# A graph attention and mixture kernel: the table stage's roots move from DVE to GpSimd, list steps come closer together, lists move in two pieces

## The chip, the cores and the metric

One core of one Trainium2 chip runs the whole kernel. The metric is the device time of one execution in microseconds (us). It is compared as the median of several executions. A row of the profile calls the engines PE (TensorE), DVE (VectorE), ACT (ScalarE), POOL (GpSimd) and SP (SyncE, which here only issues transfers).

## The reference

```python
# x: 12500 nodes x 256; src, dst: 212500 edges, sorted by dst, self loops included
def _layernorm(x): return (x - mean(x)) / sqrt(var(x) + 1e-5)
def gat_conv(x, src, dst, W, att_src, att_dst, bias, n):
    h = (x @ W).reshape(n, 4, 64)
    a_src, a_dst = (h * att_src).sum(-1), (h * att_dst).sum(-1)
    alpha = leaky_relu(a_src[src] + a_dst[dst])
    ...
h1 = relu(gat_conv(_layernorm(x), ...)); x = x + gat_conv(h1, ...)   # over the edge list, n = 12500
x = x + ffn(_layernorm(x)[None])[0]                                  # top 2 of 8 experts, layer norm at the end
```

For each destination node both convolutions take a softmax over its edges, and the weighted sum of h at their sources. In the kernel, setting the table of the first layer up is one task (layer norm of x, times W1 extended by the attention vectors), and preparing the edge lists is another: edges without their self loops, padded, in windows.

## The kernel before, in words

The kernel has four parts: the **table stage**, the two aggregation layers (gathers of table rows by GpSimd, segment sums on PE), and the FFN. The change lies in the table stage alone, the first 200 us.

The 12500 nodes are 100 blocks of 125 rows, in NT = 20 groups of TB = 5 blocks. Each group goes through the engines in this order, linked by semaphores:

- SP loads the rows of x (`load_x`, four buffers, semaphores `x_ok`), in two transfers of 112 and 13 partitions (`move_rows`).
- DVE takes the statistics of each block (`stat`, L1221), aggregates them (`moments`, L1226) and posts the negated means (`centres`, L1245, semaphore `x_mean`). It then takes 1/sqrt(var + eps) by a shift, a magic constant and three Newton steps: 12 chained instructions of 125x5 elements (`root_step`, L1232 to L1241), which are interleaved with four of the next group's five statistics; the semaphore `x_root` follows them.
- ACT subtracts the mean (`centre`, L930, semaphore `x_norm`), two blocks ahead of the block in hand; PE transposes the block (L678); ACT copies it out (L924); PE multiplies it with W1 (L694); ACT scales the product by the root on its way into `hout` (L946, semaphore `h_copied`). Only this last copy needs `x_root`.
- SP stores five blocks at a time into the table (`table<-hout`).

In the same stage DVE prepares the edge lists: 30 list steps (`list_step`, LIST_STEPS = 30), most of them one instruction over 125 x 1700 elements. A few are done behind each group. With the last one, the semaphore `s_list` lets SP store both lists to memory (`store_lists`, behind the table store of group LIST_AT) and then, when they have landed, load samples of them (`load_starts`, one group later). DVE works on the samples (`list_starts`, in group STARTS_AT - 1), PE takes the result ahead of block STARTS_AT x 5, DVE ends with `choose`. Then every engine branches, and GpSimd starts the first gather once the whole table is stored.

`Chain.link` makes an engine wait for its own last instruction. GpSimd has nothing to do in this stage besides constants at the start. Everything on one engine's queue runs in the order of the code.

Of the kernel before, what the change touches and what calls it, by code (L numbers as in the profile page):

```python
# [22 lines left out]
ALU = mybir.AluOpType  # L23
# [4 lines left out]
I32 = mybir.dt.int32  # L28
# [3 lines left out]
NBLK = 125  # L32
# [6 lines left out]
TB = 5  # L39
# [6 lines left out]
LN_EPS = 1e-5  # L46
RSQRT_MAGIC = float(0x5F3759DF)
TOP_K = 2
STARTS_AT = 19
LIST_AT = 16  # L50

# [48 lines left out]
def build(nc, x, src, dst, W1, as1, ad1, b1, W2, as2, ad2, b2, Wr, br, fW1, fb1, fW2, fb2, gamma, beta, out):  # L100
# [44 lines left out]
    with ExitStack() as ctx:  # L145
        def sb(name, shape, dt=F32):
            return ctx.enter_context(nc.sbuf_tensor(name, shape, dt))

        def sem(name):
            return ctx.enter_context(nc.semaphore(name))  # L150
# [67 lines left out]
        tab_stats = [stats_p[0:NBLK], sb("tab_stats", [NBLK, TB, 6])[:]]  # L218
        tab_mv = [mv_p[0:NBLK], sb("tab_mv", [NBLK, TB, 2])[:]]
        tab_centre = [sb(f"tab_centre{q}", [NBLK, TB]) for q in range(2)]  # L220
        stats, mv, rs, rs_i = stats_p[0:NBLK], mv_p[0:NBLK], rs_p[0:NBLK], rs_ip[0:NBLK]
# [99 lines left out]
        wait_here, g_rows_ok = sem("wait_here"), sem("g_rows_ok")  # L321
        dve_s, act_s = sem("dve_chain"), sem("act_chain")
        dve_agg_s, dve_general_s, dve_ffn_s, s_list = (sem(n) for n in (
# [71 lines left out]
        def _(sp):  # L395
            ch = Chain(sp, None)
            with nc.allow_non_contiguous_dma(reason="attention vectors and samples, one element a row"):
# [7 lines left out]
                load_x(1)  # L405
                sp.dma_start(dst_i[:, 0:EC], dst.rearrange("(p k) -> p k", p=ER)).then_inc(s_dst, 16)
                sp.dma_start(src_i, src.rearrange("(p k) -> p k", p=ER)).then_inc(s_dst, 16)
                sp.wait_ge(s_edge, 1)
# [22 lines left out]
                def store_lists():  # L431
                    sp.wait_ge(s_list, 1)
                    sp.dma_start(dpad[bass.ds(OV + 1, M)].rearrange("(p k) -> p k", p=ER), new_dst).then_inc(s_pad, 16)
                    sp.dma_start(spad[bass.ds(OV, M)].rearrange("(p k) -> p k", p=ER), new_src).then_inc(s_pad, 16)

                def load_starts():
                    sp.wait_ge(s_pad, 16 * 12)
                    sp.dma_start(firsts[:, 0, :], bass.AP(dpad.tensor, dpad.offset + (OV + 1), [[M, 1], [CE, NC]])).then_inc(s_firsts, 16)
                    sp.dma_start(firsts[:, 1, 1:NC], bass.AP(dpad.tensor, dpad.offset + CE, [[M, 1], [CE, NC - 1]])).then_inc(s_firsts, 16)
# [159 lines left out]
        def _(pool):  # L599
# [9 lines left out]
            nc.gpsimd.affine_select(out=ident[:], in_=ident[:], compare_op=ALU.not_equal, fill=1.0, base=0,  # L609
                                    pattern=[[-1, P]], channel_multiplier=1).then_inc(s_const, 1)  # L610

            pool.wait_ge(s_starts, 1)
# [489 lines left out]
        def _(dve):  # L1102
# [49 lines left out]
            def list_step(i):  # L1152

                if i == 0:
                    dve.wait_ge(s_dst, 48)
                    link(vec.tensor_tensor(pack_b, this, nxt, ALU.is_equal))
# [71 lines left out]

            def root_step(i, q):
                v, y, t, n = rs[:, 1, :], rs[:, 3 * q, :], rs[:, 2, :], rs_i[:, 0, :]  # L1230
                if i == 0:
                    return ch.do(vec.tensor_scalar(v, tab_mv[q][:, :, 1], LN_EPS, None, ALU.add))  # L1232
                if i == 1:
                    return ch.do(vec.tensor_scalar(n, v.bitcast(I32), 1, None, ALU.logical_shift_right))
                if i == 2:
                    return ch.do(vec.tensor_scalar(y.bitcast(I32), n, -1.0, RSQRT_MAGIC, ALU.mult, ALU.add))
                if i % 3 == 0:
                    return ch.do(vec.tensor_tensor(t, y, y, ALU.mult))
                if i % 3 == 1:
                    return ch.do(vec.scalar_tensor_tensor(t, t, -0.5, v, ALU.mult, ALU.mult))  # L1240
                return ch.do(vec.scalar_tensor_tensor(y, t, 1.5, y, ALU.add, ALU.mult))  # L1241

            def centres(g, c):
# [6 lines left out]
            centres(0, c)  # L1250
            extra = {STARTS_AT - 1: list_starts, NT - 1: choose}
            listed = 0
            for g in range(NT):
                q = g % 2
                if g >= 2:
                    dve.wait_ge(h_copied, (g - 1) * TB)
                for i in range(12):
                    if i % 3 == 0 and g < NT - 1:
                        m = stat(g + 1, i // 3)
                    ch.after(c)  # L1260
                    c = root_step(i, q)
                ch.after(c)
                dve.sem_inc(x_root, 1)
                if g < NT - 1:
                    done = ch.do(stat(g + 1, TB - 1))
                    if g >= 1:
                        dve.wait_ge(x_norm, g * TB)
                    c = moments(g + 1, done)
                    centres(g + 1, c)
                while g >= 1 and listed < min(LIST_STEPS, 2 * g + 1):  # L1270
                    list_step(listed)
                    listed += 1
                if g in extra:
                    extra[g]()
# [531 lines left out]
```

## Time and profile before

| what | value |
|---|---|
| median of 3 runs | 4984.45 us (4982.64 to 4987.95) |
| the profiled execution | 4993.79 us |
| its span, first to last instruction | 4991.9 us |
| PE, DVE, ACT, POOL busy | 3744.9, 3985.4, 1614.7, 3082.8 us |
| start of the first gather | 200.07 us |

The span is what the profile covers; the execution's own time is about 2 us longer. All times of rows are microseconds from the start of the span unless marked ns. Busy time is an average over the stages, so that what a change in one stage may do is read in that stage.

### The profile page before, as it was taken

How to read it: one execution, taken by the hardware profiler on the slowest of the kernel's cores; microseconds unless marked ns; L12 is line 12 of the kernel's file. 1: busy time of each engine (PE TensorE's matmuls, PEld its weight loads, DVE VectorE, ACT ScalarE, POOL GpSimd, SP SyncE). 2: the span in 40 equal slices, each digit the busy share in tenths (PEclk: the TensorE clock that was granted, in tenths of full speed). 3: DMA queues.
4: the chain of work that ended last, by engine and by line, in shares of the span. 5: the costliest groups of instructions: out<-in, count | busy, mean ns of one | idle time of the engine just before them, and what ended most of it. 6: DMA issues, size and time to landing. Idle time of an engine off the chain costs nothing.

```text
span 4991.9 us, 103646 instructions
## 1 busy us (share of the span) xinstructions
PE 3744.9 (75%) x26265; PEld 2950.3 (59%) x26265; DVE 3985.4 (80%) x19447; ACT 1614.7 (32%) x3330; POOL 3082.8 (62%) x3252
## 2 busy tenths in 40 slices
PE   6577777777777777775777777777677777779999
PEld 5455555555555555554555555555555555569998
DVE  7577777777777777776888888888888888967777
ACT  5433333333333333332222222222222222234444
POOL 0377777777777777766777777777777777600000
PEclk9788888888888888886777777777777677789999
DMA  5444444444444444444555555555555555533332
GB/s 172 123 124 124 123 124 122 125 124 122 124 124 122 124 124 123 124 111 112 141 146 138 139 141 139 142 138 142 138 140 140 134 141 139 135 91 85 96 94 75
DMA packets 400115, 629.75 MB, mean 126 GB/s; under 512 B 132895, under 2 KB 290065, under 8 KB 399757
## 3 DMA queue, kind: packets, MB, share of 16 engines
q0 software_dynamic: 155520, 438.15, 33.8%
q1 hardware_dynamic: 244253, 188.51, 13.5%
q14 instruction: 307, 2.51, 0.2%
q8 instruction: 35, 0.57, 0.0%
HBM read 541.28 MB, written 85.22 MB: 126 GB/s over the span
## 4 chain that ended last, share of the span: by engine, by line
DVE 25%; PE 22%; issue 22%; POOL 20%; DMA 7%; ACT 3%; DVEq 1%; SPq 0%; ACTq 0%; POOLq 0%
POOL G L632 20%; PE p_acc L791 7%; DMA G<-table,src_w 6%; PE p_acc L879 3%; PE p_st L875 3%; DVE G L1523 2%; DVE onehot_b L1321 2%; ACT hs L1002 2%; DVE x L1391 2%; DVE rs L1305 2%; PE p_st L718 2%; PE p_rows L758 2%; PE p_xt L879 1%; PE p_h L879 1%; DVE rB L1414 1%
## 5 line engine op out<-in xcount | busy, mean ns | idle before, releaser
L632 POOL DMA_INDIRECT G<-table,src_w x3240 | 3081.2, 951 | 1270.8 <-issue 1115.9
L791 PE MATMUL p_acc<-G,onehot 128*128 128x265 f32 x6480 | 2098.5, 485 | 161.2 <-DVE G L1523 159.1
L791 PEld LDWEIGHTS p_acc<-G,onehot 128*128 128x128 f32 x6480 | 1527.7, 245 | 518.4 <-DVE G L1523 163.5
L1523 DVE TENSOR_TENSOR G<-G,p_h 128x512 f32<-128x512 f32 x1728 | 1049.9, 645 | 16.7 <-DVE x L1391 10.9
L1321 DVE TENSOR_SCALAR onehot_b<-node_iota_b,dloc 128x128 bf16<-128x128 bf16 x3240 | 724.4, 270 | 0.1
L985 ACT COPY hT<-p_xt 128x256 f32<-128x256 f32 x216 | 80.4, 372 | 1870.3 <-PE p_xt L742 1870.3
L718 PE MATMUL p_st<-ident_b,onehot_b 128*128 128x128 bf16 x3240 | 313.2, 251 | 469.7 <-DVE onehot_b L1321 469.6
L718 PEld LDWEIGHTS p_st<-ident_b,onehot_b 128*128 128x128 bf16 x3240 | 224.4, 112 | 582.4 <-issue 319.3
L961 ACT COPY onehotT<-p_st 128x1024 bf16<-128x1024 bf16 (+1 forms) x432 | 412.0, 954 | 376.4 <-PE p_st L718 369.5
L729 PE MATMUL p_expand<-parts_q,onehotT 128*128 128x8 bf16 x9720 | 327.6, 169 | 249.1 <-ACT onehotT L961 248.8
L729 PEld LDWEIGHTS p_expand<-parts_q,onehotT 128*128 128x128 bf16 x9720 | 303.6, 103 | 273.2 <-ACT onehotT L961 268.3
L970 ACT CAST onehot<-onehot_b 128x1920 fp32r<-128x1920 bf16 x216 | 384.7, 1781 | 0.0
L1417 DVE COPY vF<-G 128x60 f32<-128x60 f32 x216 | 46.9, 217 | 422.0 <-DMA G<-table,src_w 371.2
L1002 ACT ACTIVATE hs<-hself,self_s 128x64 f32<-128x64 f32 x864 | 230.0, 336 | 33.4 <-ACT self_s L998 20.0
L994 ACT COPY hout<-p_h 128x264 f32<-128x264 f32 x108 | 40.8, 378 | 611.7 <-PE p_h L751 611.7
L758 PE MATMUL p_rows<-ident,rF 128*4 128x128 f32 x216 | 59.5, 276 | 226.1 <-DVEq L1432 225.5
L758 PEld LDWEIGHTS p_rows<-ident,rF 128*4 128x4 f32 x216 | 17.7, 82 | 305.9 <-DVEq L1432 304.6
L1723 DVE TENSOR_TENSOR hid_lo<-G,hid_hi 128x500 fp32r<-128x500 f32 x200 | 131.2, 677 | 68.7 <-ACT hid_hi L1071 58.2
L1374 DVE SCALAR_TENSOR_TENSOR num<-hs,p_acc 128x256 f32<-128x256 f32 x216 | 91.0, 421 | 104.7 <-ACT hs L1002 104.6
L1085 ACT ACTIVATE G<-p_st,eb 128x500 f32<-128x500 f32 x100 | 67.8, 678 | 279.6 <-PE p_st L875 273.9
L1413 DVE TENSOR_TENSOR_SCAN rF<-penF,vF 128x64 f32<-128x64 f32 x432 | 122.5, 284 | 0.1
L1391 DVE SCALAR_TENSOR_TENSOR x<-num,self_s,xres 128x64 f32<-128x64 f32 x432 | 94.8, 281 | 34.1 <-DVE xres L1379 34.1
(284 smaller groups left out, 6197.8 us busy)
## 6 DMA issues: line engine op xcount, KB each, us to landing
G<-table,src_w POOLq DMA_INDIRECT x3240
hself<-table SPq DMA_DIRECT2D x216, 132.0 KB, 2.2
table<-hout SPq DMA_DIRECT2D x108, 132.0 KB, 1.9
x_d<-x SPq DMA_DIRECT2D x108, 128.0 KB, 2.6
xn_d<-xn SPq DMA_DIRECT2D x108, 128.0 KB, 3.0
xT_d<-hT SPq DMA_DIRECT2D x108, 128.0 KB
xres<-in_x SPq DMA_DIRECT2D x107, 128.0 KB, 2.5
G<-xT_d SPq DMA_DIRECT2D x25, 500.0 KB, 6.6
```

The lines of the kernel that those rows point to most:

```text
L632: pool.indirect_dma_start(out=G[r][:, t, 0:HWX], out_offset=None, in_=tables[l], in_offset=bass.IndirectOffsetOnAxis(ap=src_w[q][:, t:t + ...
L718: m = pe.transpose(bankt[:, (t - lo) * P:(t - lo + 1) * P], onehot_b[q][:, t, :], ident_b[:])
L729: m = pe.matmul(p_expand[:, t * 8:t * 8 + 8], onehotT[:, t, :], parts_q[q][:, k, :], start=(k == 0), stop=(k == 2))
L758: m = pe.transpose(p_rows[0:HEADS, i * P:(i + 1) * P], a, ident[:])
L791: m = pe.matmul(p_acc[q][:, 0:GW], onehot[q][:, t, :], G[r][:, t, :], start=(t == 0), stop=(t == T - 1))
L879: return pe.matmul(obank[j][0:NBLK, 0:D], h[:, n, j * NBLK:(j + 1) * NBLK], w[:, n // FT, n % FT, :], start=first, stop=last)
L961: nc.scalar.copy(onehotT[:, lo:hi, :], p_stb[(gi + q * (NGROUPS_ST % 2)) % 2][:, 0:(hi - lo) * P].rearrange("p (t n) -> p t n", n=P)).then ...
L970: nc.scalar.copy(onehot_r[q], onehot_b[q][:]).then_inc(s["wide_ok"], 1)
L1002: m = nc.scalar.activation(hs[:, h * C:(h + 1) * C], hself[r][:, h * C:(h + 1) * C], ACT.Copy, scale=self_s[:, 3, h:h + 1])
L1321: m = vec.tensor_scalar(onehot_b[q][:, t, :], node_iota_b[:, :], dloc[:, t:t + 1], None, ALU.is_equal)
L1391: m = vec.scalar_tensor_tensor(res[:, hc], num[:, hc], self_s[:, 4, h:h + 1], more[:, hc], ALU.mult, ALU.add)
L1523: vec.tensor_tensor(hv, hv, p_weight[:, t0:t1, :].unsqueeze(3).to_broadcast([P, t1 - t0, HEADS, C]), ALU.mult).then_inc(s["prod_ok"], 1)
```

## The change

GpSimd takes the roots: var + eps, the power -0.5, and one Newton step, six chained instructions of 125x5 elements a group, each group as soon as its means are posted. DVE's `root_step` is gone, so is the interleaving. DVE now runs (5g)//2 + 2 - done list steps behind group g (two or three) in place of two; LIST_AT goes from 16 to 12 and STARTS_AT from 19 to 18, with `list_starts` in group 16 in place of 18. The transfers of whole lists (loads of dst and src, both list stores) are issued as 112 and 13 partitions each in place of 125.

```diff
-STARTS_AT = 19
-LIST_AT = 16
+STARTS_AT = 18
+LIST_AT = 12
...
-                sp.dma_start(dst_i[:, 0:EC], dst.rearrange("(p k) -> p k", p=ER)).then_inc(s_dst, 16)
-                sp.dma_start(src_i, src.rearrange("(p k) -> p k", p=ER)).then_inc(s_dst, 16)
+                move_rows(sp, dst_i[:, 0:EC], dst.rearrange("(p k) -> p k", p=ER), s_dst)
+                move_rows(sp, src_i, src.rearrange("(p k) -> p k", p=ER), s_dst)
...
-                    sp.dma_start(dpad[bass.ds(OV + 1, M)].rearrange("(p k) -> p k", p=ER), new_dst).then_inc(s_pad, 16)
-                    sp.dma_start(spad[bass.ds(OV, M)].rearrange("(p k) -> p k", p=ER), new_src).then_inc(s_pad, 16)
+                    move_rows(sp, dpad[bass.ds(OV + 1, M)].rearrange("(p k) -> p k", p=ER), new_dst, s_pad)
+                    move_rows(sp, spad[bass.ds(OV, M)].rearrange("(p k) -> p k", p=ER), new_src, s_pad)
...
-                    sp.wait_ge(s_pad, 16 * 12)
+                    sp.wait_ge(s_pad, 16 * 14)
...
+            ch = Chain(pool, pool_s)
+            gp = nc.gpsimd
+            ch.link(gp.memset(neg_half[:], -0.5))
+            for g in range(NT):
+                q = g % 2
+                v, y, t = rs[:, 1, :], rs[:, 3 * q, :], rs[:, 2, :]
+                pool.wait_ge(x_mean, g + 1)
+                if g >= 2:
+                    pool.wait_ge(h_copied, (g - 1) * TB)
+                ch.link(gp.tensor_scalar(v, tab_mv[q][:, :, 1], 1.0, LN_EPS, ALU.mult, ALU.add))
+                ch.link(gp.tensor_tensor(y, v, neg_half[:], ALU.pow))
+                ch.link(gp.tensor_tensor(t, y, y, ALU.mult))
+                ch.link(gp.tensor_tensor(t, t, v, ALU.mult))
+                ch.link(gp.tensor_scalar(t, t, -0.5, 1.5, ALU.mult, ALU.add))
+                gp.tensor_tensor(y, y, t, ALU.mult).then_inc(x_root, 1)
...
-            extra = {STARTS_AT - 1: list_starts, NT - 1: choose}
+            extra = {STARTS_AT - 2: list_starts, NT - 1: choose}
             listed = 0
             for g in range(NT):
-                q = g % 2
-                if g >= 2:
-                    dve.wait_ge(h_copied, (g - 1) * TB)
-                for i in range(12):
-                    if i % 3 == 0 and g < NT - 1:
-                        m = stat(g + 1, i // 3)
-                    ch.after(c)
-                    c = root_step(i, q)
-                ch.after(c)
-                dve.sem_inc(x_root, 1)
                 if g < NT - 1:
-                    done = ch.do(stat(g + 1, TB - 1))
+                    for j in range(TB):
+                        m = stat(g + 1, j)
+                    done = ch.do(m)
                     if g >= 1:
                         dve.wait_ge(x_norm, g * TB)
+                        dve.wait_ge(x_root, g)
                     c = moments(g + 1, done)
                     centres(g + 1, c)
-                while g >= 1 and listed < min(LIST_STEPS, 2 * g + 1):
+                while g >= 1 and listed < min(LIST_STEPS, (5 * g) // 2 + 2):
                     list_step(listed)
                     listed += 1
```

DVE before, the end of its work for group 1 and the first list steps (`rs` holds the roots, `xg` and `xng` the packed lists, `G` the edge lists and x):

```order
L1241 SCALAR_TENSOR_TENSOR rs<-rs 125x5
L1221 BN_STATS stats<-G 125x6
L1238 TENSOR_TENSOR rs<-rs 125x5
L1240 SCALAR_TENSOR_TENSOR rs<-rs 125x5
L1241 SCALAR_TENSOR_TENSOR rs<-rs 125x5
L1221 BN_STATS stats<-G 125x6
L1226 BN_AGGR mv<-stats 125x2 x5
L1245 TENSOR_SCALAR tab_centre<-mv 125x5
L1156 TENSOR_TENSOR xg<-G 125x1700
L1158 TENSOR_REDUCE kept<-xg 125x4
L1160 TENSOR_TENSOR xng<-G 125x1700
```

And with the change, at the same place (the line numbers are 17 higher for the same code, 3 for the centres):

```order
L1238 BN_STATS stats<-G 125x6 x5
L1243 BN_AGGR mv<-stats 125x2 x5
L1248 TENSOR_SCALAR tab_centre<-mv 125x5
L1173 TENSOR_TENSOR xg<-G 125x1700
L1175 TENSOR_REDUCE kept<-xg 125x4
L1177 TENSOR_TENSOR xng<-G 125x1700
L1179 SCALAR_TENSOR_TENSOR xng<-xng,G 125x1700
```

The roots between the statistics are gone, and a fourth list step stands behind group 1. On GpSimd, whose queue held the constants and then the gathers, one group of roots now reads (the first one; 20 such stand one behind the other ahead of the branch):

```order
L615 MEMSET neg_half 125x5
L622 TENSOR_SCALAR rs<-mv 125x5 [waits x_mean,pool_chain]
L623 TENSOR_TENSOR rs<-rs,neg_half 125x5 [waits pool_chain]
L624 TENSOR_TENSOR rs<-rs 125x5 [waits pool_chain]
L625 TENSOR_TENSOR rs<-rs 125x5 [waits pool_chain]
L626 TENSOR_SCALAR rs<-rs 125x5 [waits pool_chain]
L627 TENSOR_TENSOR rs<-rs 125x5 [waits pool_chain]
```

L623 is the power. The list store on SP's queue before, behind the store of group 16, where no more rows of x are loaded (`firsts` are the samples):

```order
L433 DMA dpad<-xng 125x1616
L434 DMA spad<-G 125x1616
L388 DMA table<-hout 112x1320
L389 DMA table<-hout 13x1320
L438 DMA firsts<-dpad 1x108x1
L439 DMA firsts<-dpad 1x107x1
```

With the change it stands behind the store of group 12, and the samples are followed by rows of x that are still to be loaded:

```order
L389 DMA dpad<-xng 112x1616
L390 DMA dpad<-xng 13x1616
L389 DMA spad<-G 112x1616
L390 DMA spad<-G 13x1616
L389 DMA G<-in_x 112x1280
L390 DMA G<-in_x 13x1280
L389 DMA table<-hout 112x1320
L390 DMA table<-hout 13x1320
L439 DMA firsts<-dpad 1x108x1
L440 DMA firsts<-dpad 1x107x1
L389 DMA G<-in_x 112x1280
L390 DMA G<-in_x 13x1280
```

## Rows read from the trace of the kernel before

**Rows 1.** In order of time, POOL: constants, then the first gathers.
```profile
0.87 0.10 POOL L602 MEMSET G<- 125x1 int32 x1
...
2.01 0.29 POOL L609 TENSOR_SCALAR_AFFINE_SELECT ident<-ident 128x128 f32<-128x128 f32 x1 [0.17 <-POOL rt L607]
...
200.07 1.10 POOL L632 DMA_INDIRECT G<-table,src_w  x1 [197.76 <-issue]
201.47 0.95 POOL L632 DMA_INDIRECT G<-table,src_w  x1 [0.31 <-issue]
202.72 0.95 POOL L632 DMA_INDIRECT G<-table,src_w  x1 [0.30 <-issue]
```

**Rows 2.** In order of time, SP's issues, and DVE's first use of the samples.
```profile
161.37 0.88 SPq L433 DMA_DIRECT2D dpad<-xng  x1
...
177.67 0.90 SPq L438 DMA_DIRECT2D firsts<-dpad  x1
...
181.23 0.06 DVE L1127 MEMSET firsts<- 1x1 f32 x1 [15.64 <-DMA firsts<-dpad]
...
194.44 0.33 SPq L388 DMA_DIRECT2D table<-hout  x1
```

**Rows 3.** Stretches: length, busy PE, PEld, DVE, ACT, POOL, clock, DMA share, GB/s.
```profile
16.00:30.00 14.00, 12.80 (x52) 9.56 (x51) 2.83 (x17) 7.79 (x22) 0.00 (x0) 1.00 0.50 159
...
33.50:172.80 139.30, 110.64 (x528) 80.41 (x528) 121.01 (x436) 99.73 (x269) 0.00 (x0) 0.98 0.54 166
```

**Rows 4.** Waits from 0 to 200 us: us in total, times, longest.
```profile
ACT hout L946 <- DVEq L1263: 36.0, 16, 5.0
...
ACT hT L924 <- PE p_xt L678: 14.1, 2, 13.6
...
DVE stats L1221 <- DMA G<-in_x: 11.0, 1, 11.0
```

**Rows 5.** In order of time, ACT, eight blocks without a wait: start, duration.
```profile
162.44 0.48 ACT L946 ACTIVATE hout<-p_h,rs 125x264 f32<-125x264 f32 x1
...
172.01 0.48 ACT L946 ACTIVATE hout<-p_h,rs 125x264 f32<-125x264 f32 x1
```

**Rows 6.** In order of time, ACT, blocks 2 to 5.
```profile
24.34 0.50 ACT L930 ACTIVATE G<-G,tab_centre 125x256 f32<-125x256 f32 x1
...
27.45 0.48 ACT L946 ACTIVATE hout<-p_h,rs 125x264 f32<-125x264 f32 x1
...
33.57 0.48 ACT L946 ACTIVATE hout<-p_expand,rs 125x264 f32<-125x264 f32 x1 [4.98 <-DVEq L1263]
```

**Rows 7.** In order of time, DVE, one group with its roots.
```profile
106.11 0.43 DVE L1221 BATCH_NORM_STATS2 tab_stats<-G 125x6 f32<-125x256 f32 x1
...
110.64 1.04 DVE L1187 TENSOR_SCALAR G<-xg 125x1700 int32<-125x1700 int32 x1
```

**Rows 8.** In order of time, DVE, group 0, whose roots come later.
```profile
12.36 1.73 DVE L1221 BATCH_NORM_STATS2 stats<-G 125x6 f32<-125x256 f32 x5
14.12 0.45 DVE L1226 BATCH_NORM_AGGREGATE mv<-stats 125x2 f32<-125x6 f32 x5
...
14.68 0.42 DVE L1221 BATCH_NORM_STATS2 tab_stats<-G 125x6 f32<-125x256 f32 x1
```

**Rows 9.** List steps by line, 0 to 205 us: busy us, mean ns, idle before.
```profile
L1189 DVE SCALAR_TENSOR_TENSOR xg<-G,xng 125x1700 int32<-125x1700 int32 x3 | 5.8, 1921 | 0.0
...
L1207 DVE TENSOR_TENSOR_SCAN xng<-G 125x1616 f32<-125x1616 f32 x1 | 3.5, 3517 | 0.0
...
L1187 DVE TENSOR_SCALAR G<-xng 125x1700 int32<-125x1700 int32 x3 | 3.1, 1048 | 0.1
...
L1191 DVE COPY_PREDICATED xg<-G,xng 125x1684 int32<-125x1684 int32 x1 | 2.1, 2109 | 0.0
```

**Rows 10.** The chain that ended last, its longest pieces up to 205 us: start, us.
```profile
11.70 18.46 DMA G<-in_x
...
162.29 15.36 DMA spad<-G
```

More of the change, by code:

```diff
@@ L219, in build @@
         tab_mv = [mv_p[0:NBLK], sb("tab_mv", [NBLK, TB, 2])[:]]
+        neg_half = sb("neg_half", [NBLK, TB])
         tab_centre = [sb(f"tab_centre{q}", [NBLK, TB]) for q in range(2)]
@@ L321, in build @@
         wait_here, g_rows_ok = sem("wait_here"), sem("g_rows_ok")
-        dve_s, act_s = sem("dve_chain"), sem("act_chain")
+        dve_s, act_s, pool_s = sem("dve_chain"), sem("act_chain"), sem("pool_chain")
         dve_agg_s, dve_general_s, dve_ffn_s, s_list = (sem(n) for n in (
@@ L1154, in list_step @@
                 if i == 0:
-                    dve.wait_ge(s_dst, 48)
+                    dve.wait_ge(s_dst, 80)
                     link(vec.tensor_tensor(pack_b, this, nxt, ALU.is_equal))
@@ L1227, in moments @@
                 return ch.do(m)
[L1229 to L1241, printed above, removed]
             def centres(g, c):
```

## The prediction

> **What bounds the kernel now.** The change touches only what runs before the first gather, so I first cut the head of the run into stretches by the windows, then asked the list of waits what ended the idle time there, then read single instructions in order of time. The rest of the run (the two aggregation layers and the FFN) starts when the table is stored and is taken to keep its length: none of its instructions changes. What counts is the start of the first gather, 200.07 us [rows 1], which follows the issue of the last table store (194.44 us [rows 2]) by 5.63 us. I look for the new time of that store.
>
> In 33.5 to 172.8 us DVE is busy 121.0 of 139.3 us and ACT 99.7 [rows 3]. The list of waits names three holes: ACT waits 36.0 us in 16 pieces for x_root, which DVE posts behind the root steps; 13.6 us at once for PE, which itself waits for the samples of the lists that DVE gets only after a wait of 15.6 us on a DMA; and DVE waits 11.0 us for the rows of group 2 [rows 2, 4]. When ACT isn't held, it needs 1.196 us a block: eight blocks lie between the two scale copies at 162.44 and 172.01 us [rows 5]. So the table stage is bound by DVE for most of its length, by a DMA at both ends, and by ACT's own work only in short stretches.
>
> **If ACT were never held.** Its scale copy of block 4 starts at 27.45 us [rows 6]. The remaining 95 blocks at 1.196 us put block 99 at 141.1 us and, with 0.5 us for the copy itself, the last store at 141.6 us: 52.8 us ahead of 194.44. This is the most there is to gain; now each term that takes from it.
>
> **Roots off DVE.** One group with its interleaved roots costs DVE 4.53 us (106.11 to 110.64 us [rows 7]); five statistics, the aggregation and the centres alone cost 2.32 us (12.36 to 14.68 us [rows 8]). So 2.21 us a group leaves DVE, which makes 0.18 us for each of the 12 root instructions.
>
> **More list steps a group.** Steps of 1700 elements with two inputs take 1.92 us, the shift 1.05, the predicated copy 2.11, the scan 3.52 [rows 9]; I add 0.03 us of gap each (1.95, 1.07, 2.14) and 0.18 us for each short instruction, as for the roots. DVE now runs 4, 3, 2, 3, 2, ... steps behind the centres. The centres of group 2 can't come before ACT has centred block 4 (24.34 us plus 0.50 [rows 6]), which with the aggregation and the centres (0.6 us) is 25.5 us. From there to the centres of group 10 lie 8 groups of 2.32 us (18.6) and list steps 0 to 21: six long ones 11.7, the eight short ones of step 6 1.5, steps 7 to 9 6.05, and four rounds of shift, select, copy 20.6, together 39.9. So group 10 is ready at 84.0 us. An unheld ACT centres its first block 0.78 us ahead of the scale copy of block 48, at 27.45 + 44 x 1.196 - 0.78 = 79.3 us. DVE is 4.7 us late. The same sum gives 1.2 us for group 7 and 4.5 us for group 12 (95.8 against 91.3 us); the delays of single groups are not added, since a late ACT is met by the next centres earlier. After step 29 DVE has only 2.32 us a group against ACT's 5.98, so 4.7 us is all DVE takes: store at 146.3 us, 48.1 us early. ACT becomes the bound.
>
> **Roots on GpSimd.** No row shows an arithmetic instruction or a power there. The nearest are a memset of one column at 0.10 us and the select of 128 x 128 at 0.29 us; the far one is an indirect DMA, 0.95 us, started every 1.25 to 1.40 us [rows 1]. Six chained instructions thus cost between 6 x 0.1 and 6 x 1.25 = 7.5 us. With five elements in a row I take 0.3 us each plus 0.1 us for the link, 2.4 us a group. ACT wants the root of a group 2 x 1.196 + 0.78 = 3.17 us after it takes that group's first centre, so a chain up to 3.2 us is hidden even when the centres come just in time; up to about 6 us it costs its excess once (2.5 us at 5.7), not for each group, since it runs beside the next group. Above 5.98 us a group GpSimd is the bound: at 7.5 us its last root falls at 14.8 + 20 x 7.5 = 164.8 us and the gain shrinks to 24 us.
>
> DVE and GpSimd side by side: the profile of before has no row of the two together in this stage. The roots run just while DVE does list steps, most with two inputs. If GpSimd gets in only after them, a chain of 2.4 us ends some 4.5 + 2.4 us behind the centres, 3.7 us over the cover, once. I book 2 us between this and nothing. The Trainium skill ("SBUF — State Buffer", section "Who interferes with whom") speaks against the change: a DVE instruction with two SBUF inputs, or in a two-port mode, and a GpSimd one that reads SBUF block each other for a whole instruction. No run here shows it yet. By that rule the 2 us become about 4 and DVE pays as well, which is the second rival.
>
> **Transfers in two pieces.** The destination and source lists are issued ahead of group 2's rows, which land only at 30.16 us (11.70 + 18.46 [rows 10]). The list store, two transfers issued from 161.37 us, lands at 177.65 [rows 2, 10]. From 16 to 30 us the transfers move 159 GB/s with half of the DMA engines' time busy, 2.2 MB in all [rows 3]; if the pieces of 112 fill the other half too, 318 GB/s move the same 2.2 MB in 7.0 us, by 23.0 us. Group 2's rows are then there before the 24.8 us from which they cost nothing. If the pieces change nothing and they stay at 30.16, the centres come at 32.5, DVE's whole list part shifts by 7 us, and that much of the gain is gone. The halfway share speaks for the first, which I take. The Trainium skill ("DMA: Bandwidth & Descriptors", section "Why a DMA increments its semaphore by 16 and not by 1") says a transfer uses the largest number up to 16 that divides its slowest dimension: 5 engines for 125 rows, 16 for 112. By that rule, the landing at 30.16 us agrees and the new one comes before 24.8.
>
> **The end of the lists.** Step 29 now ends near 105 us, just behind the store of group 12 (block 64: 27.45 + 60 x 1.196 + 4.7, about 104.4 us). Even if the list store took 16.3 us as now, it would land at 121.7, the samples (3.6 us, from 177.67 to 181.23) at 125.3, the 17 short instructions of DVE at 128.4; PE wants it ahead of block 90, near 135 us. So the hole of 13.6 us closes by the earlier place alone. On SP's queue the wait now stands ahead of the rows of groups 18 and 19, which DVE wants some 14 blocks (16 us) after they may be loaded, and of the store of group 14: at the slow rate (issued at 121.7, in place within the 5.6 us that the last store needs, wanted by ACT for block 80 at 123) that costs ACT up to 4 us.
>
> **Sum.** 52.8 - 4.7 - 2 = 46.1 us. The profiled execution took 4993.79 us (span 4991.9), so it would take 4947.7; the median of the runs is 9.3 us lower, 4984.45, and I forecast 4984.45 - 46 = 4938 us. Within 0.2% (10 us) counts as no change.
>
> **The rivals.**
> - **DVE is held up by GpSimd.** Each of six root instructions might stop DVE for its 0.3 us: 1.8 us on each of the 11 list groups, 20 us more lateness, gain 26 us, 4958. For it: both work at the same moments; against it: the six are over in 2.4 us of a group of 6.8, and whichever engine waits spares the other. 0.12.
> - **GpSimd becomes the bound, but below the break-even.** A chain of 6 to 8.7 us gives 4940 to 4984, at 7.5 us 4960. For it: only the far row; 0.10.
> - **GpSimd makes it slower.** With 20 chains one behind the other from 14.8 us, the store reaches 194.4 us at 8.7 us a chain: that needs a power of about 6.7 us instead of 0.3. At 12 us a chain the store falls at 260 us, time 5050. For it: nothing bounds the power from above but an indirect DMA's 0.95 us. 0.10.
> - **The front stays slow**: group 2 and the lists land as late as now. Gain 39 us less a few for SP's queue, 4945 to 4955. 0.07.
> - The forecast, ACT bound: 0.61, with a range of its own from 4930 (DVE's lateness half as long, nothing on GpSimd) to 4945 (both costs doubled).
>
> **How the numbers follow.** The range 4930 to 4961 holds the forecast, the first and fourth rivals and half of the second. Faster: all but the slower case, its edge and the last of the second, 0.87; slower 0.11; same 0.02.
>
> **What would show it.** ACT's waits for the root sum to under 8 us instead of 36.0 (now GpSimd's semaphore), and its total wait for centres is near 5. Scale copies 1.2 us apart from block 55 on. DVE's wait for the rows of group 2 ends before 25 us. No wait of PE for the samples. First gather near 154 us. The chain of six on GpSimd spans under 3.2 us where DVE is idle or runs statistics. The prediction is wrong if that chain is longer than 6 us, if DVE's 1.92 us steps get longer beside it, or if the layers behind change their length.

## The result, and the profile after

| | before | after |
|---|---|---|
| time, median of 4 runs (lowest to highest), us | 4983.55 (4982.51 to 4987.95) | 4945.8 (4941.88 to 4947.23) |
| profiled execution: time, span, us | 4993.79, 4991.9 | 4945.42, 4943.6 |
| last table store issued, us | 194.44 | 150.73 |
| first gather, us | 200.07 | 156.29 |
| median less first gather, us | 4783.5 | 4789.5 |

The ratio is 0.9921, interval 0.9904 to 0.9939: 37.75 us faster by the medians, where 46 were forecast. The profiled executions lie 48.4 us apart, but that of before was some 10 us above its own median, so the medians and the first gather are used below. The first gather came 43.8 us earlier (46.1 forecast). What follows it took 6 us longer by the medians; the ratio's interval is 8 us to either side, so this 6 alone is hardly more than a measurement of this pair can tell (the profiled pair alone would even say 4.5 us shorter, by its spans: 4991.9 - 200.07 against 4943.6 - 156.29). The experiments below bring more kernels to it.

**ACT and DVE in the table stage.** First the stretches of after (length, busy PE, PEld, DVE, ACT, POOL, clock, DMA share, GB/s), then who waited for whom from 18 to 152 us (total, times, longest):

```profile
16.00:30.00 14.00, 13.00 (x57) 10.04 (x58) 8.53 (x22) 9.67 (x28) 5.86 (x14) 1.00 0.92 230
33.50:130.00 96.50, 89.89 (x439) 65.82 (x438) 83.07 (x226) 81.74 (x220) 63.49 (x90) 0.98 0.72 219
25.00:108.00 83.00, 77.60 (x378) 56.95 (x378) 79.53 (x171) 70.13 (x189) 60.28 (x72) 0.98 0.69 206
93.00:107.00 14.00, 14.00 (x72) 10.51 (x71) 13.53 (x32) 13.22 (x37) 11.09 (x14) 1.00 0.75 226
```

```profile
ACT hout L963 <- POOL rs L627: 6.9, 6, 2.8
...
ACT hout L963 <- PE p_h L711: 4.5, 7, 1.6
...
ACT hout L963 <- DMA table<-hout: 1.5, 1, 1.5
```

```profile
DVE tab_mv L1243 <- ACT G L947: 5.7, 3, 3.6
...
DVE stats L1238 <- DMA G<-in_x: 5.0, 1, 5.0
```

ACT waits 6.9 us for a root instead of 36.0 [rows 4] and is busy 0.85 of the stretch instead of 0.72 [rows 3]. PE's wait of 13.6 us for the samples is gone. DVE now also waits for ACT (5.7 us on one of its two buffers), but all of this comes after 108 us, when the list steps are over. From 25 to 108 us DVE is still the fullest engine, 79.5 of 83.0 us, and waits 0.2 us in all; what changed is that ACT now keeps up with it but for the 6.9 us. So DVE and ACT share the bound up to there, and behind it the blocks run at their own pace.

That pace need not be ACT's own. Where nothing holds a block (93 to 107 us), PE is busy 14.00 of 14.00 us and ACT 13.22; in the stretch of before from which the 1.196 us a block was read (162.44 to 172.01 us) it is 9.54 and 9.02 of 9.57. PE's ends are modelled, and no run makes either engine's part shorter, so which of the two sets the 1.196 us isn't shown. The sum doesn't depend on it.

In the stretch from 16 us the DMA engines are busy 0.92 instead of 0.50, at 230 instead of 159 GB/s.

DVE in order of time: the rows of group 2 are there at 22.17 us after a wait of 4.99 us (11.0 before), and the centres of groups 2, 10 and 12 come at 24.69, 84.58 and 96.59 us, where the sum had 25.5, 84.0 and 95.8. The first use of the samples comes at 123.72 us, without a wait.

```profile
22.17 1.73 DVE L1238 BATCH_NORM_STATS2 stats<-G 125x6 f32<-125x256 f32 x5 [4.99 <-DMA G<-in_x]
...
24.69 0.17 DVE L1248 TENSOR_SCALAR tab_centre<-mv 125x5 f32<-125x5 f32 x1
...
84.58 0.17 DVE L1248 TENSOR_SCALAR tab_centre<-mv 125x5 f32<-125x5 f32 x1
...
96.59 0.17 DVE L1248 TENSOR_SCALAR tab_centre<-mv 125x5 f32<-125x5 f32 x1
```

SP's issues in order of time: the list store, the samples, the last table store.

```profile
107.86 1.31 SPq L389 DMA_DIRECT2D dpad<-xng  x1
...
117.65 0.90 SPq L439 DMA_DIRECT2D firsts<-dpad  x1
...
150.73 0.32 SPq L389 DMA_DIRECT2D table<-hout  x1
```

From the issue of the list store to the issue that waits for it pass 9.8 us, where [rows 2] have 16.3. Table and list stores have one line now, since both go through the function that cuts 125 rows into 112 and 13.

**The roots on GpSimd.** The first two steps of a chain with nothing beside it; then in order of time on all engines the chain of group 2 while DVE does list steps (other engines' rows left out); then the start of group 10's chain beside a shift:

```profile
15.05 0.20 POOL L622 TENSOR_SCALAR rs<-mv 125x5 f32<-125x5 f32 x1 [12.69 <-DVE tab_centre L1248]
15.33 1.20 POOL L623 TENSOR_TENSOR rs<-rs,neg_half 125x5 f32<-125x5 f32 x1
```

```profile
26.73 1.92 DVE L1175 TENSOR_REDUCE kept<-xg 125x4 f32<-125x1700 f32 x1
...
27.43 0.20 POOL L622 TENSOR_SCALAR rs<-mv 125x5 f32<-125x5 f32 x1 [7.15 <-ACT hout L963]
...
27.71 1.17 POOL L623 TENSOR_TENSOR rs<-rs,neg_half 125x5 f32<-125x5 f32 x1
...
28.69 1.93 DVE L1177 TENSOR_TENSOR xng<-G 125x1700 f32<-125x1700 int32 x1
...
28.96 1.71 POOL L624 TENSOR_TENSOR rs<-rs 125x5 f32<-125x5 f32 x1
...
30.65 1.93 DVE L1179 SCALAR_TENSOR_TENSOR xng<-xng,G 125x1700 f32<-125x1700 f32 x1
...
30.75 1.88 POOL L625 TENSOR_TENSOR rs<-rs 125x5 f32<-125x5 f32 x1
...
32.62 1.73 DVE L1238 BATCH_NORM_STATS2 tab_stats<-G 125x6 f32<-125x256 f32 x5
...
32.72 0.20 POOL L626 TENSOR_SCALAR rs<-rs 125x5 f32<-125x5 f32 x1
```

```profile
84.65 1.04 DVE L1204 TENSOR_SCALAR G<-xng 125x1700 int32<-125x1700 int32 x1
...
84.84 0.91 POOL L622 TENSOR_SCALAR rs<-mv 125x5 f32<-125x5 f32 x1 [2.12 <-DVE tab_centre L1248]
```

Free, the power takes 1.17 to 1.20 us and the other steps 0.20 us with 0.08 us to the next; the chain is 2.6 us. Beside DVE's TENSOR_REDUCE and statistics it keeps that. Beside a step with two inputs GpSimd's instruction ends together with DVE's (28.69 + 1.93 = 30.62, and 28.96 + 1.71 = 30.67), so 0.20 us become 1.71 and 1.88. The shift, with one input, holds it too: 0.20 us become 0.91, ending with DVE's 84.65 + 1.04. From group 2 to group 13 the chains take 4.2 to 6.15 us (the longest is that of group 7, 62.78 to 68.93), 5.4 on average. DVE itself isn't held, by line over 0 to 205 us,

```profile
L1206 DVE SCALAR_TENSOR_TENSOR xg<-G,xng 125x1700 int32<-125x1700 int32 x3 | 5.8, 1926 | 0.1
```

against 1921 ns for the same step in [rows 9]. The Trainium skill ("SBUF — State Buffer", section "Who interferes with whom") says that a DVE instruction with two SBUF inputs and a GpSimd one that reads SBUF exclude each other, and that the first to issue decides who waits; these rows agree where GpSimd came second. Where it came first they don't: the power ran from 27.71 to 28.88 us, and the two-input step that DVE began at 28.69 took its usual 1.93 us.

### The profile page after: what moved, and what is told of

It is laid out like the page before. It is cut to its first block, busy times and chain, and to the rows that moved or that the text cites. A ratio compares the mean times of both kernels' runs of the same rounds, so it can differ in the third digit from the quotient of the medians.

```text
span 4943.6 us, 103523 instructions
## 1 busy us (share of the span) xinstructions
PE 3715.7 (75%) x26265; PEld 2925.9 (59%) x26265; DVE 3956.7 (80%) x19207; ACT 1615.4 (33%) x3330; POOL 3153.7 (64%) x3373
## 4 chain that ended last, share of the span: by engine, by line
DVE 24%; issue 23%; PE 22%; POOL 21%; DMA 6%; ACT 3%; DVEq 1%; SPq 0%; ACTq 0%; POOLq 0%
POOL G L649 21%; PE p_acc L808 6%; DMA G<-table,src_w 5%; PE p_acc L896 3%; PE p_st L892 3%; DVE G L1519 2%; DVE onehot_b L1317 2%; ACT hs L1019 2%; DVE x L1387 2%; DVE rs L1301 2%; PE p_st L735 2%; PE p_xt L896 1%; PE p_h L896 1%; PE p_rows L775 1%; DVE rB L1410 1%
## 5 line engine op out<-in xcount | busy, mean ns | idle before, releaser
L1317 DVE TENSOR_SCALAR onehot_b<-node_iota_b,dloc 128x128 bf16<-128x128 bf16 x3240 | 739.3, 276 | 0.1
```

The costliest lines, as they stand in the source:

```text
L1317: m = vec.tensor_scalar(onehot_b[q][:, t, :], node_iota_b[:, :], dloc[:, t:t + 1], None, ALU.is_equal)
```

## The experiments

The undo of one part, or one part alone, tells what each is worth in the stage (first gather) and behind it (median less first gather). Kernels "before plus" start from the kernel before, the others from the changed one. The kernel before, run again beside them, had medians of 4983.03 to 4985.42 us.

| run | median (lowest to highest), us, runs | ratio, interval | first gather | behind it |
|---|---|---|---|---|
| e1 before plus roots on GpSimd | 4972.07 (4966.7 to 4973.39), 9 | 0.9972, 0.9962 to 0.9982 | 166.96 | 4805.1 |
| e2 before plus lists in two pieces | 4968.05 (4964.8 to 4971.83), 5 | 0.9964, 0.9949 to 0.9978 | 186.11 | 4781.9 |
| e3 before plus the new pace | 4982.16 (4977.22 to 4989.9), 10 | 0.9996, 0.9986 to 1.0005 | 196.98 | 4785.2 |
| e4 old pace | 4960.73 (4959.22 to 4965.22), 4 | 0.9953, 0.9936 to 0.9969 | 156.48 | 4804.2 |
| e5 lists whole | 4963.49 (4960.07 to 4967.48), 4 | 0.9958, 0.9942 to 0.9975 | 171.96 | 4791.5 |
| e6 three Newton steps | 4970.89 (4963.92 to 4974.58), 8 | 0.9973, 0.9962 to 0.9984 | 177.99 | 4792.9 |
| e7 no Newton step | 4945.79 (4945.43 to 4947.64), 4 | 0.9926, 0.991 to 0.9943 | 155.26 | 4790.5 |
| e8 statistics ahead of list steps | 4949.47 (4942.32 to 4950.62), 4 | 0.9929, 0.9912 to 0.9946 | 156.01 | 4793.5 |
| e9 3 idle instructions | 4960.94 (4960.07 to 4962.23), 4 | 0.9952, 0.9935 to 0.9968 | 156.38 | 4804.6 |
| e10 11 idle | 4945.06 (4942.36 to 4945.65), 4 | 0.9918, 0.9902 to 0.9935 | 157.13 | 4787.9 |
| e11 64 idle | 4939.8 (4934.81 to 4943.39), 4 | 0.9906, 0.9889 to 0.9922 | 157.13 | 4782.7 |
| e12 267 idle | 4944.99 (4944.52 to 4947.83), 4 | 0.9921, 0.9905 to 0.9938 | 157.90 | 4787.1 |

**e1, only the roots move.** Before, with the GpSimd loop of the diff in place of `root_step`.

> The kernel before with one part of the change: the roots on GpSimd. Lists in one piece, two list steps a group, list store behind group 16 as before. Theory A (DVE's length per group is the bound, and its roots are what makes it so): DVE needs 2.32 + 3.6 = 5.9 us a group, ACT 5.98, so ACT runs unheld to the end of the lists, where the hole is still there (about 10 us). First gather at 160 to 165 us against 200.1 before and 156.3 after; about 37 us faster than before. Rival B (the gain comes from the earlier end of the lists, not from the roots): first gather at 190 us or later, under 10 us faster. Rival C (from the transfers in two pieces): no gain beyond a few us.

```profile
ACT hT L941 <- PE p_xt L695: 13.9, 2, 13.5
...
DVE firsts L1144 <- DMA firsts<-dpad: 17.1, 1, 17.1
```

The list of waits has no long wait for the root any more, but the hole at the samples is as large as before (13.5 us; DVE waits 17.1 us for them). The first gather comes 33.1 us earlier, at 166.96, 2 us behind the range expected, and some 21 of these are given back behind it.

**e2, only the transfers in two pieces**; the source list is changed likewise, and the semaphore counts follow.

```diff
-                sp.dma_start(dst_i[:, 0:EC], dst.rearrange("(p k) -> p k", p=ER)).then_inc(s_dst, 16)
+                move_rows(sp, dst_i[:, 0:EC], dst.rearrange("(p k) -> p k", p=ER), s_dst)
...
-                    sp.dma_start(dpad[bass.ds(OV + 1, M)].rearrange("(p k) -> p k", p=ER), new_dst).then_inc(s_pad, 16)
+                    move_rows(sp, dpad[bass.ds(OV + 1, M)].rearrange("(p k) -> p k", p=ER), new_dst, s_pad)
```

> The kernel before with one part of the change: whole-list transfers as 112 and 13 partitions. Theory A: DVE's wait for group 2 shrinks from 11.0 to about 3 us, its chain starts 8 us earlier, and the list store takes 10 instead of 16 us, which takes 6.5 us from the hole at the end: first gather near 185.5 us, 14 us faster. Rival C (the pieces are what the whole change gains): 30 us or more faster. Rival D (the pieces do nothing): first gather within 2 us of 200.1.

```profile
DVE firsts L1127 <- DMA firsts<-dpad: 9.3, 1, 9.3
...
ACT hT L924 <- PE p_xt L678: 7.3, 2, 6.8
...
DVE stats L1221 <- DMA G<-in_x: 3.1, 1, 3.1
```

DVE's wait for group 2 falls from 11.0 to 3.1 us and PE's hole from 13.6 to 6.8, together 14.7 us; the first gather comes 14.0 us earlier and nothing is lost behind it. The Trainium skill ("DMA: Bandwidth & Descriptors", section "Why a DMA increments its semaphore by 16 and not by 1") has 5 engines for 125 rows and 16 for 112: both waits got shorter, as it would have it.

**e3, only the new pace of the list steps**; `list_starts` moves to group 16 with it.

```diff
-STARTS_AT = 19
-LIST_AT = 16
+STARTS_AT = 18
+LIST_AT = 12
...
-                while g >= 1 and listed < min(LIST_STEPS, 2 * g + 1):
+                while g >= 1 and listed < min(LIST_STEPS, (5 * g) // 2 + 2):
```

> The kernel before with one part of the change: two to three list steps a group, list store behind group 12, samples used in group 16; roots stay on DVE, lists in one piece. Theory A: the same DVE work up to the last list step, then ACT bound and no hole: first gather near 189.5 us, 10.6 us faster. Rival B (the hole at the end is all of it, 40 us): first gather near 160 us.

```profile
ACT hout L946 <- DMA table<-hout: 7.1, 1, 7.1
...
DVE tab_stats L1221 <- DMA G<-in_x: 6.8, 1, 6.8
```

```profile
139.30 0.87 SPq L433 DMA_DIRECT2D dpad<-xng  x1
...
156.65 0.90 SPq L438 DMA_DIRECT2D firsts<-dpad  x1
```

The first gather gains 3.1 us, not 10.6. The issues of SP show 17.4 us from the list store to the samples. For the last 7.8 of these (from 148.83 us, behind a table store) SP stands, and neither the rows of the last groups nor table stores go out: DVE waits 6.8 us for rows and ACT 7.1 us for a store. The hole of PE has only moved to SP's queue. Behind the first gather the time stays.

**e4, the changed kernel with the old pace** (the edit of e3 the other way round).

> The changed kernel with two list steps a group, list store behind group 16 and samples in group 18 as before; roots on GpSimd and split transfers stay. Theory A: DVE (5.9 us a group) is never late for ACT, but a hole of some 3 to 4 us comes back at the end: first gather at 153 us, 3 us earlier than in the changed kernel (156.3), so the faster pace gains nothing once the roots are gone. Rival B (closing the hole is worth its 13.6 us): first gather at 165 us or later.

```profile
ACT hT L941 <- PE p_xt L695: 6.5, 2, 6.1
```

The hole at the samples is back (6.1 us), yet the first gather is at 156.48, against 156.29 (153 was expected). So with roots and transfers changed the new pace is worth nothing in this stage. But the kernel is 15 us slower, all behind the first gather, where not one instruction differs. This led to e9.

**e5, the changed kernel with whole list transfers** (the edit of e2 the other way round).

> The changed kernel with the lists moved in one piece of 125 partitions as before. Theory A: group 2's rows land at 30 us instead of 22, DVE's whole list part shifts by 7 us or more, and the slower list store on SP's queue costs ACT up to 4 us: first gather at 163 to 167 us, against 156.3. Rival D (the pieces do nothing behind a GpSimd that sets the pace): first gather within 2 us of 156.3.

```profile
ACT hout L963 <- DMA table<-hout: 13.1, 2, 8.6
...
DVE stats L1238 <- DMA G<-in_x: 11.7, 1, 11.7
```

```profile
114.35 0.86 SPq L434 DMA_DIRECT2D dpad<-xng  x1
...
131.50 0.90 SPq L439 DMA_DIRECT2D firsts<-dpad  x1
```

Without the pieces the first gather comes 15.7 us later, past the 167 that was the upper end expected. The wait for group 2 is back at 11.7 us. From the list store to the samples pass 17.2 us, in the last 9.5 of which SP stands (from 122.01 us), and ACT waits 13.1 us for stores. The prediction put this second price at up to 4 us.

**e6, three Newton steps instead of one**, which lengthens the chain from 6 to 14 instructions.

```diff
-                ch.link(gp.tensor_tensor(t, y, y, ALU.mult))
-                ch.link(gp.tensor_tensor(t, t, v, ALU.mult))
-                ch.link(gp.tensor_scalar(t, t, -0.5, 1.5, ALU.mult, ALU.add))
+                for step in range(3):
+                    ch.link(gp.tensor_tensor(t, y, y, ALU.mult))
+                    ch.link(gp.tensor_tensor(t, t, v, ALU.mult))
+                    ch.link(gp.tensor_scalar(t, t, -0.5, 1.5, ALU.mult, ALU.add))
+                    if step < 2:
+                        ch.link(gp.tensor_tensor(y, y, t, ALU.mult))
```

> The changed kernel with three Newton steps on GpSimd instead of one: eight more chained instructions a group, 8 x 0.28 = 2.2 us when nothing holds them. Theory A (an instruction of GpSimd that reads is held until the DVE instruction with two inputs that runs beside it has ended, so the chain is longer than its own 2.7 us in list groups): more instructions meet more list steps, the chain grows to 7 us and over in list groups, and first gather moves from 156.3 to 160 to 170 us. Rival E (GpSimd's share is covered whatever it takes up to 6 us): first gather within 1.5 us of 156.3.

```profile
ACT hout L966 <- POOL rs L630: 19.7, 8, 5.0
```

The first gather comes 21.7 us later, at 177.99, past the 170 that was the upper end expected. Free, the eight more instructions would add 8 x 0.28 = 2.2 us to a chain of 2.6. The wait of ACT for the root, 19.7 us instead of 6.9, is more than that paid once: held by DVE the chains of groups 4 to 12 take 7.1 to 11.5 us (group 4: 44.47 to 55.97 us, and the next begins at 56.05), more than the 5.98 us of five blocks, and then the excess is paid in each such group. GpSimd's length is thus a real limit, near but above the chain of six.

**e7, the power alone**, four instructions fewer.

```diff
-                ch.link(gp.tensor_tensor(y, v, neg_half[:], ALU.pow))
-                ch.link(gp.tensor_tensor(t, y, y, ALU.mult))
-                ch.link(gp.tensor_tensor(t, t, v, ALU.mult))
-                ch.link(gp.tensor_scalar(t, t, -0.5, 1.5, ALU.mult, ALU.add))
-                gp.tensor_tensor(y, y, t, ALU.mult).then_inc(x_root, 1)
+                gp.tensor_tensor(y, v, neg_half[:], ALU.pow).then_inc(x_root, 1)
+                pool.wait_ge(x_root, g + 1)
```

> The changed kernel with the Newton step left out: GpSimd takes the power alone (the roots are then less exact; nothing else is left out). Theory A: the chain falls from six instructions to two, 1.7 us unheld, ACT's waits of 6.9 us for the root vanish: first gather near 151 us. Rival F (what ACT lost there it loses to late centres instead, as DVE is 4.7 us late anyway): first gather within 2 us of 156.3.

```profile
ACT hout L960 <- POOL rs L623: 6.0, 6, 1.7
```

The first gather moves by 1.0 us and ACT still waits 6.0 us for the root. So the Newton step costs almost nothing at this length; most of the wait is there before it begins, from the late centres and the first two instructions. These two take 1.45 us free and 3.0 to 5.0 us in groups 3 to 13: the hold by DVE falls on them and stays.

**e8, the statistics of the group after next ahead of the list steps**, so that GpSimd's chain starts beside instructions that don't hold it.

```diff
             for g in range(NT):
-                if g < NT - 1:
+                if g == 0:
                     for j in range(TB):
-                        m = stat(g + 1, j)
+                        m = stat(1, j)
                     done = ch.do(m)
+                if g < NT - 1:
...
                     centres(g + 1, c)
+                    if g < NT - 2:
+                        for j in range(TB):
+                            m = stat(g + 2, j)
+                        done = ch.do(m)
```

> The changed kernel with one change of order on DVE: the five statistics of the group after next stand directly behind the centres, ahead of the list steps, so that GpSimd's chain runs beside one-input instructions. DVE's work is the same. Theory A: the power and its forerunner are never held, the chain is 3 to 4.5 us instead of up to 6.5, first gather at 152 to 154 us. Rival F: within 1.5 us of 156.3.

```profile
ACT hout L963 <- POOL rs L627: 5.0, 4, 2.6
```

```profile
44.98 1.90 POOL L624 TENSOR_TENSOR rs<-rs 125x5 f32<-125x5 f32 x1
...
46.96 1.89 POOL L625 TENSOR_TENSOR rs<-rs 125x5 f32<-125x5 f32 x1
```

The wait for the root falls by 1.9 us and the first gather by 0.3. The edit doesn't free the chain, though: it spares the power and its forerunner, and the steps behind them are held instead, as the two rows of group 4 show. The chains of groups 2 to 13 take 4.3 to 7.0 us, 5.7 on average, where 5.4 were there before and 3 to 4.5 were expected. So e8 doesn't show what the hold costs, and no run takes it away. An estimate from rows of after: all waits of ACT for the root together are 6.9 us, and with a free chain ACT would instead meet DVE's late centres (84.58 us for group 10, where the prediction's unheld ACT wants them at 79.3). The hold is then worth under 2 us.

**e9 to e12, idle instructions ahead of the layers.** They stand behind the table stage, once, and nothing waits for the semaphore that they raise; e9 has 3 of them, e10 11, e11 64, e12 267. DVE has 619 instructions in the trace ahead of the first gather with the old roots, 352 in the changed kernel, 355 in e4: e9 makes the changed kernel's count 355, e12 619. The other kernels fall into the same groups: e2 and e3 have 619, e1 has 355, e5 to e8 have 352.

```diff
             dve.wait_ge(s_late, LATE_LOADS)
+            for _ in range(3):
+                dve.sem_inc(wait_here, 1)
```

> The changed kernel with 3 idle instructions (semaphore increments that nobody waits for) on DVE behind its table-stage work, where it waits 14 us anyway, and ahead of the aggregation loops. The time behind the first gather was 4784 us with 619 DVE instructions ahead of it (roots on DVE), 4790 with 352 (roots on GpSimd, new pace) and 4805 with 355 (roots on GpSimd, old pace). Theory P (the place of DVE's loop in its instruction stream sets what the turn of the second layer's loop costs): with 355 it is the slow value again, time about 4961 us, with the table stage as in the changed kernel (first gather 156.3). Rival Q (it is the old pace of the list steps that leaves something behind): time within 3 us of 4946.

> As before, 11 idle instructions: 363 ahead of the first gather, the same as 619 counted in blocks of 128 instructions (8 KB, the size of the instruction transfers in the trace). Theory P with blocks of 8 KB: the time behind the first gather is that of the kernel before, 4784 us, so 4940 us in all, 6 us less than the changed kernel. Rival Q: within 3 us of 4946.

> As before, 64 idle instructions (416 ahead of the first gather). Theory P gives a third value that nothing here foretells, some 4935 to 4965 us, by over 3 us apart from 4946 or from the run with 11; first gather stays at 156.3. Rival Q: within 3 us of 4946.

> As before, 267 idle instructions: 619 ahead of the first gather as in the kernel before, which fit in DVE's wait if one takes under 0.05 us. Theory P: the time behind the first gather is 4784 us as before, 4940 us in all; under blocks of 8 KB it agrees with the run with 11, under another rule of place it need not. Rival Q: within 3 us of 4946.

The list of waits from 2400 to 4200 us, in the second layer, first of the changed kernel, then of e4, then of e9:

```profile
POOL G L649 <- PE p_acc L808: 55.4, 18, 5.6
...
DVE vF L1413 <- issue: 47.9, 16, 3.4
```

```profile
POOL G L649 <- PE p_acc L808: 74.8, 43, 5.8
...
DVE run_end L1332 <- issue: 3.3, 15, 0.2
...
DVE G L1519 <- issue: 3.1, 15, 0.2
```

```profile
POOL G L649 <- PE p_acc L808: 74.2, 39, 5.5
...
DVE run_end L1334 <- issue: 3.3, 15, 0.2
...
DVE G L1521 <- issue: 3.1, 15, 0.2
```

Three idle instructions cost 15 us and give e4's time (4960.94 against 4960.73) and e4's waits: two further places at which DVE waits 0.2 us for its own next instruction, 15 times in this stretch, and 19 us more in which GpSimd waits for PE. In the changed kernel DVE stands 3.4 us at most at the copy into vF, 16 times in this stretch (47.9 us); one such turn, in order of time, is

```profile
3466.31 0.21 DVE L1413 COPY vF<-G 128x60 f32<-128x60 f32 x1 [3.26 <-issue]
...
3472.05 0.94 POOL L649 DMA_INDIRECT G<-table,src_w  x1 [5.59 <-PE p_acc L808]
```

where GpSimd's next gather waits 5.59 us for PE. That DVE's place in its instruction stream alone moves this program by 15 us is shown. The Trainium skill ("Runtime: NRT & Kernel Launch", section "Instruction fetch mechanics") says that instructions are fetched in blocks of 256 and that a taken branch out of the two blocks at hand must wait for a fetch; the waits with issue as their releaser agree in kind, and e10 and e12, 256 apart, agree in time (4787.9 and 4787.1 us behind the first gather). Two kernels don't make a period. The expectation drawn for e10, back to 4940, missed by 5 us, and so did e12's: both lie within the 3 us of 4946 that rival Q had. e11, for which only a third value was expected, came to 4939.8. In e12 the condition failed too: an idle instruction takes 0.095 us, not under 0.05, and DVE is through with them only at 166.7 us, well into the first layer; but its first copy into vF comes 20.65 us behind the first gather, against 20.59 in the changed kernel, so this delay is absorbed. The exact rule stays open.

Put side by side, the time behind the first gather goes with DVE's count: 4781.9 to 4785.2 us in the three kernels with 619 and no idle instructions (before, e2, e3), 4789.5 to 4793.5 in the five with 352 (the changed kernel, e5 to e8), 4804.2 to 4805.1 in the three with 355 (e1, e4, e9). Pace and pieces differ within these groups, and none spreads by more than 4.0 us. The length of GpSimd's stream shows no more within the group of 352: it has 165 instructions ahead of the first gather in the changed kernel, 325 in e6 and 87 in e7, and the three lie within 3.4 us.

## Why the prediction was right, and where it was not

- **The bound and the sum: right in the main.** DVE was the bound by its roots. Without them it is late by only some us while its list steps last (79.5 of 83.0 us busy), and behind them the pace of 1.196 us a block holds, which may be PE's as well as ACT's. The stage gained 43.7 us up to the last store (194.44 to 150.73), forecast 46.1. The parts alone give 33.1 (e1), 14.0 (e2) and 3.1 us (e3), in sum 50.2, against 43.8 for all three together: they overlap. Of the 2.4 us that the stage fell short, 1.5 are a wait of ACT for a table store behind the list store; the prediction had it for the slow rate alone and put it at nothing for the fast one.
- **DVE's lateness: right in time, wrong in what shows it.** The three centres came within 1 us of the sum. But ACT has no wait for centres, where near 5 us were forecast; what DVE is late by shows as wait for the root, since that follows the centres on GpSimd.
- **GpSimd's price: the total right, the parts wrong, so partly luck.** 6.9 us for the root against under 8, and with no wait for centres 6.9 replaces 4.7 + 2. But the power takes 1.20 us, not 0.3; a small step 0.20, not 0.3: 2.6 us free against 2.4. And held by DVE the chain passes the cover of 3.2 us in every list group and, with 6.15 us in group 7, once the 6 us that the prediction named as a sign of being wrong. The excess isn't paid in each group: ACT's longest wait for the root is 2.8 us and all together are 6.9, as the prediction said for chains up to 6 us, and e6 shows what happens past that. e7 and e8 shorten or shift the chain but leave the hold, so they don't measure it.
- **The first rival: half of it happened.** The exclusion is real, but GpSimd waits and DVE doesn't (1926 against 1921 ns), so its 20 us of DVE's time never came. The two rivals with a slow power failed on 1.20 us.
- **The pieces: right in time, not in rate.** Group 2 landed at 22.17 us, forecast by 23.0. But from 16.00 to 22.17 us the DMA engines, fully busy (1.01), moved 236 GB/s and not 318, which is 1.5 MB and not 2.2. The time came out since the 4.3 us ahead of that stretch were faster too (261 instead of 204 GB/s) and since not all of the 2.2 MB had to move before these rows: that is luck. The list store took 9.8 us instead of 16.3. What a slow store on SP's queue costs was mis-sized: "up to 4 us" against 13.1 us of ACT's waits in e5. The term hung on the slow rate, so it didn't enter the sum.
- **The end of the lists: it closed, but it was not needed.** With the roots gone e4 has the hole of 6.1 us and the same first gather.
- **The step that failed: that the layers behind keep their length.** It gave all but 2 us of the miss: 4789.5 against 4783.5 us, 6 us, beside 2.4 in the stage. Their instructions are unchanged but stand 267 places earlier in DVE's stream. e9 shows that such a shift can cost 15 us; e10 to e12 move the rest between 4782.7 and 4787.9. That the groups by count keep together (619, 352, 355, see e9 to e12) speaks for it as the cause of the 6 us as well. It isn't shown that this and nothing else made them: e12, back at the old count, has 4787.1, 3.6 us above before, all within what a run's interval allows. The idle instructions were put on DVE alone; of GpSimd's stream only e6 and e7 tell something, and they move the layers by 3.4 and 1.0 us. e1 has the same count of 355 as e4 and e9 and loses the same (4805.1, 4804.2 and 4804.6 us), without having been shifted by itself.

The best version measured is e11, the changed kernel with 64 idle instructions: 4939.8 us, ratio 0.9906 (0.9889 to 0.9922), which overlaps the changed kernel's interval.

## What to carry to other kernels

Small instructions on a bound engine are worth moving to an idle one even where some get ten times longer there, if the whole chain, as long as it gets beside the other engine's work, stays near or below the period in which its user wants the next result; work out that period first. A transfer's row count that cuts badly shows as half-busy DMA engines, and a wait for it on an in-order queue holds up what stands behind it: in e5 9.5 us of SP standing went with 13.1 us of ACT's waits. When code ahead of a loop is added or removed, time the untouched part by itself (end less its first instruction): here it moved by up to 22 us with not one of its instructions changed.

## What the runs showed of the hardware that was not expected

- Where DVE's loop stands in its instruction stream changes the time by 15 us with 3 instructions, 0.3% of the kernel (e9), more than the Newton step, the pace of the lists and the statistics' order together.
- GpSimd's power on 125 x 5 takes 1.17 to 1.20 us, six times its multiply (0.20 us).
- An instruction of 0.20 us on GpSimd issued during a two-input one of DVE ends some 0.05 us behind it and shows 1.71 and 1.88 us in group 2. The one-input shift of 1.04 us holds it as well (0.91 us), TENSOR_REDUCE and the statistics don't (0.20 us). DVE loses nothing (1926 against 1921 ns).
